# Second chunk's convolution without the wait for the first's offset copy, values copied earlier, fewer filler matmuls, bases third, and a new order of layer 1's norms

**Trace summary.** The page is one execution under the profiler, slowest core; times in us unless marked ns, Lnnn a source line. Parts: engine busy times, 40 slices in busy tenths (PEclk is TensorE's granted clock), DMA queues, the critical chain, the costliest instruction groups (busy, mean ns, idle before and its releaser), DMA issues.

```text
span 140.2 us, 3079 instructions
## 1 busy us (share of the span) xinstructions
PE 121.3 (87%) x1252; PEld 101.7 (72%) x1252; DVE 99.5 (71%) x211; ACT 63.9 (46%) x130; POOL 34.3 (24%) x49
## 2 busy tenths in 40 slices
PE   3999859986899989999899989997879997979770
PEld 3687659975899879997898869775557664647450
DVE  6559996282898398985999379978472879692620
ACT  3979698539945586046952057100400452040100
POOL 8950003209201800018000594050030010111000
PEclk9999986999999999999999999999999999999998
DMA  2930000066899995200000000000000000000033
GB/s 84 237 51 0 0 0 5 0 169 142 194 229 212 219 185 118 64 0 0 0 0 5 0 0 0 0 5 0 2 0 5 5 5 0 0 5 0 8 71 77
DMA packets 8078, 7.34 MB, mean 52 GB/s; under 512 B 4734, under 2 KB 6944, under 8 KB 8064
## 3 DMA queue, kind: packets, MB, share of 16 engines
q1 hardware_dynamic: 7456, 6.62, 21.6%
q10 hardware_dynamic: 608, 0.52, 1.5%
HBM read 2.22 MB, written 0.52 MB: 20 GB/s over the span
## 4 chain that ended last, share of the span: by engine, by line
PE 42%; DVE 29%; issue 12%; ACT 6%; DMA 3%; SPq 3%; POOL 1%; POOLq 1%; DVEq 0%; ACTq 0%
PE bank L1080 9%; DVE part L839 7%; PE bank L1125 6%; PE bank L1068 6%; PE bank L1103 4%; DVE prod L831 4%; DVE vd L951 3%; DMA w_v_s<-in_w_v 3%; PE bank L1245 3%; PE bank L1212 3%; PE bank L1041 2%; DVE part L801 2%; PE bank L1114 2%; DVE pooled L957 2%; DVE bn L671 2%
## 5 line engine op out<-in xcount | busy, mean ns | idle before, releaser
L839 DVE TENSOR_TENSOR part<-vd,bank 128x512 f32<-128x512 f32 (+2 forms) x25 | 19.6, 831 | 13.2 <-PE bank L1114 12.3
L831 DVE TENSOR_TENSOR prod<-hat,prod 128x576 f32<-128x576 f32 (+2 forms) x25 | 21.3, 918 | 3.0 <-ACT hat L563 3.0
L1025 PE MATMUL bank<-ones_r 128*128 128x512 f32 x72 | 19.9, 430 | 2.1 <-POOL w_pair L413 2.1
L1125 PE MATMUL bank<-cst,part 128*128 128x128 f32 x168 | 20.3, 273 | 0.8 <-DVE part L839 0.8
L1125 PEld LDWEIGHTS bank<-cst,part 128*128 128x128 f32 x168 | 18.6, 140 | 1.9 <-DVE part L839 1.7
L1025 PEld LDWEIGHTS bank<-ones_r 128*128 128x128 f32 x72 | 14.5, 208 | 5.2 <-POOL w_pair L413 2.1
L1103 PE MATMUL bank<-cst,prod 128*128 128x128 f32 x144 | 17.4, 272 | 0.8 <-ACT vd L505 0.8
L1103 PEld LDWEIGHTS bank<-cst,prod 128*128 128x128 f32 x144 | 16.1, 140 | 1.2 <-ACT vd L505 0.9
L1080 PE MATMUL bank<-w_cross,g_cross 128*128 128x432 f32 (+1 forms) x90 | 16.7, 337 | 0.3 <-DVE w_cross L814 0.3
L326 POOL TENSOR_TENSOR prod<-prod 128x640 f32<-128x640 f32 (+1 forms) x5 | 6.4, 1274 | 41.5 <-DVE prod L831 41.5
L1080 PEld LDWEIGHTS bank<-w_cross,g_cross 128*128 128x128 f32 x90 | 15.4, 205 | 0.9 <-issue 0.4
(11 more groups left out here) (103 smaller groups left out, 184.9 us busy)
## 6 DMA issues: line engine op xcount, KB each, us to landing
vd<-vd SPq DMA_DIRECT2D x2, 840.0 KB, 9.2
vd<-vd SPq DMA_DIRECT2D x2, 784.0 KB, 14.7
vd<-vd SPq DMA_DIRECT2D x2, 300.0 KB, 4.7
prod<-in_w_off SPq DMA_DIRECT2D x1, 486.0 KB, 5.9
vd<-vd SPq DMA_DIRECT2D x2, 224.0 KB, 4.8
w_s<-in_w SPq DMA_DIRECT2D x4, 72.0 KB, 6.4
wc_s<-in_wc SPq DMA_DIRECT2D x2, 144.0 KB, 4.1
wp_s<-in_wp SPq DMA_DIRECT2D x4, 72.0 KB, 2.4
```

The costliest lines, as they stand in the source:

```text
L831: return nc.vector.tensor_tensor(cells[:, STEP0[i]:STEP0[i] + n], hat[:, c % 2, at + 3:at + 3 + n, 0:ck].rearrange("p d (k s) -> p d k s", ...
L839: return nc.vector.tensor_tensor(to.rearrange("p d (q e) -> p d q e", e=HD), moved_by, weights.unsqueeze(3).to_broadcast([P, n, cx, HD]), ...
L1025: nc.tensor.matmul(ps.rearrange("p (a q) -> p a q", q=P), ones_r[:, :], ones_r[:, :].unsqueeze(1).to_broadcast([P, 4, P]), start=True, sto ...
L1125: last = nc.tensor.matmul(comb_bank[:, j * P:(j + 1) * P], part[:, n % PARTS, d, j * P:(j + 1) * P], ident, start=(m == 0 and d == 0 and j ...
```

**Old kernel.**

| what | value |
|---|---|
| median of 3 runs | 142.0 us (140.74 to 142.09) |
| the profiled execution's own time, and its span | 142.17 us, 140.2 us |
| mean granted TensorE clock of the span | 0.985 |
| busy: TensorE, VectorE, ScalarE, GpSimd | 87%, 71%, 46%, 24% |
| TensorE busy and granted clock, 9.4 to 18.4 us | 7.43 us of 9.0, 1.00 |
| the same, 18.4 to 32 us | 12.16 us of 13.6, 0.87 |
| the same, 44 to 62 us | 17.28 us of 18.0, 1.00 |
| the same, 62 to 80 us | 17.38 us of 18.0, 1.00 |
| the same, 80 to 100 us | 17.80 us of 20.0, 1.00 |
| ScalarE's copy of the second range into `g_pair` (L494) | 16.87 to 17.64 us |
| last step of the output convolution, last result, end | to 135.8, 136.7, 140.2 us |

**Task.**

```python
# GN = group norm over 32 groups, all tensors float32, x is 8 x 64 x 16 x 16
# layer 0: deformable attention with 8 heads and 3x3 taps
v = einsum('oc,nchw->nohw', Wv, GN(x))
offsets = conv3x3(GN(x), off_w) + off_b          # 144 channels: x and y of each tap
aw = sigmoid(conv3x3(GN(x), attn_w) + attn_b)    # 72 channels
# each tap samples v bilinearly at its grid point plus its offset, outside is 0
head_out = einsum('nhckxy,nhkxy->nhcxy', sampled, aw)
x = x + einsum('oc,nchw->nohw', Wo, head_out)
# layer 1: corner pooling
h = GN(x)
pool1 = cummax_down(relu(conv3x3(h, p1_w) + p1_b))
pool2 = cummax_right(relu(conv3x3(h, p2_w) + p2_b))
p_gn1 = GN(conv3x3(pool1 + pool2, p_w)) * p_g + p_b
gn1 = GN(conv1x1(h, c1_w)) * g1_g + g1_b
x = x + relu(conv3x3(relu(p_gn1 + gn1), c2_w) + c2_b)
```

**Change tried.** Four things are changed. The convolution of chunk 1 no longer waits for the copy of chunk 0's offsets, and ScalarE copies the first half of the values ahead of chunk 0's row hats. The filler matmuls ahead of chunk 3 and chunk 4 go from 16 and 10 to 4 and 3. In chunks 2, 3 and 4 the bases are applied third, and row 2's steps last. In layer 1 the norms are done in the order skip 0, pooled 0, skip 1, pooled 1: the affine of skip 0 moves behind the second half's maxima and the pooled statistics of half 0, and the matmuls of the group means move to other taps of the convolutions.

```diff
--- before.py
+++ after.py
@@ -66,8 +66,7 @@
 BASE0 = 16
 CELLS = 21
 GROUPS = ((0, 8, 2), (8, 16, 5))
-APPLY = ((0,), (1,), (2,), (3, 4))
-TERMS = (4, 4, 4, 4, 5)
+APPLY = (((0,), (1,), (2,), (3, 4), ()),) * 2 + (((0,), (1,), (), (3, 4), (2,)),) * 3
 VCOLS = W + 3
 PIECES = (0, 5, VCOLS)
 RANGES = ((0, 4), (4, 9), (9, PW))
@@ -75,12 +74,12 @@
 LOW_TAPS = (0, 2, KS)
 BEFORE = (0, 0, 1, 0, 0)
 BETWEEN = ((0, 2), (0,), (0,), (), ())
-WARM_LOAD, WARM_START, WARM_CHUNK = 11, 26, (0, 0, 0, 16, 10)
+WARM_LOAD, WARM_START, WARM_CHUNK = 11, 26, (0, 0, 0, 4, 3)
 WARM_IN = (5, 4, 0)
 PARTS = 5
 
 
-G0, G_IN, G_C1, G_P, NORMS = 0, 1, 3, 5, 7
+G0, G_IN, G_C1, G_P, NORMS = 0, 1, (3, 5), (4, 6), 7
 
 
 C_GB = 0
@@ -296,8 +295,8 @@
             return ap.rearrange("p (y x) -> p y x", x=W)
 
         def group_stats(s):
-            b, q = {G0: (7, 0), G_IN: (5, 0), G_IN + 1: (4, 0), G_C1: (2, HW), G_C1 + 1: (6, HW), G_P: (0, HW),
-                    G_P + 1: (4, HW)}[s]
+            b, q = {G0: (7, 0), G_IN: (5, 0), G_IN + 1: (4, 0), G_C1[0]: (2, HW), G_C1[1]: (6, HW), G_P[0]: (0, HW),
+                    G_P[1]: (4, HW)}[s]
             return bank[b][:, q:q + 3 * HALF]
 
         def cell_blocks(c, g):
@@ -585,8 +584,8 @@
             sizes_and_modulation(0)
             row_distances(0)
             copy_high(2)
+            copy_values(0)
             row_hats(0)
-            copy_values(0)
             short_of(0)
             steps_x(0)
             copy_values(1)
@@ -623,28 +622,27 @@
                                      bias=b12_s[lo, 0:1]).then_inc(r12_ready, 1)
 
             def affine_c(g):
-                act.wait_ge(norm_ready, g + 2)
+                act.wait_ge(norm_ready, G_C1[g] - 1)
                 for r in range(2):
                     last = nc.scalar.activation(c_aff[:, DUO * g + r, :], pair_banks(C1_BANK[g])[:, r],
-                                                ACT.Identity, bias=ab[:, G_C1 + g, 3, r:r + 1],
-                                                scale=ab[:, G_C1 + g, 2, r:r + 1])
+                                                ACT.Identity, bias=ab[:, G_C1[g], 3, r:r + 1],
+                                                scale=ab[:, G_C1[g], 2, r:r + 1])
                 last.then_inc(caff_ready, 1)
 
             def second_input(g):
                 n = DUO * g
                 act.wait_ge(pre_ready, n + 1)
                 nc.scalar.activation(inner(g2, n, 1)[:, 0], rows_cols(pre[:, n, :]), ACT.Relu,
-                                     bias=ab[:, G_P + g, 3, 0:1]).then_inc(g2_ready, 1)
+                                     bias=ab[:, G_P[g], 3, 0:1]).then_inc(g2_ready, 1)
 
             act.wait_ge(ld_vec, 32)
             act.wait_ge(x1_ready, 1)
             nc.scalar.activation(x1_b, x1[:, :, :], ACT.Identity, bias=vec_s[:, 4:5]).then_inc(x1_b_ready, 1)
             branches(0)
             branches(1)
-            affine_c(0)
-            affine_c(1)
-            second_input(0)
-            second_input(1)
+            for g in range(2):
+                affine_c(g)
+                second_input(g)
             for n in range(1, HALF, 2):
                 act.wait_ge(res_ready, n + 1)
                 for half, rows in enumerate((lo, hi)):
@@ -887,15 +885,17 @@
                 if c == NC - 1:
                     ve.wait_ge(prod_ready, ND * NC)
                     window_test()
-                for m, rows in enumerate(APPLY):
+                for m, rows in enumerate(APPLY[c]):
                     if c and m == 2:
                         residual(c - 1)
-                    apply_steps(rows)
-                if c == NC - 1:
-                    ve.wait_ge(flag_ps, 1)
-                    link(nc.vector.tensor_reduce(vtotal[:, :], bank[1][0:1, 0:2 * NC], AX_X, ALU.add))
-                    nc.vector.tensor_copy(vcount[:, :], vtotal[:, :]).then_inc(flag_sb, 1)
-                apply_bases()
+                    if c == NC - 1 and m == ND - 1:
+                        ve.wait_ge(flag_ps, 1)
+                        link(nc.vector.tensor_reduce(vtotal[:, :], bank[1][0:1, 0:2 * NC], AX_X, ALU.add))
+                        nc.vector.tensor_copy(vcount[:, :], vtotal[:, :]).then_inc(flag_sb, 1)
+                    if rows:
+                        apply_steps(rows)
+                    else:
+                        apply_bases()
 
             def window_test():
                 ve.wait_ge(far_test, NC)
@@ -937,7 +937,7 @@
 
             def c1_stats(g):
                 ve.wait_ge(c_ps, g + 1)
-                norm_stats(G_C1 + g, [pair_banks(C1_BANK[g])[:, r] for r in range(2)])
+                norm_stats(G_C1[g], [pair_banks(C1_BANK[g])[:, r] for r in range(2)])
 
             def reverse(ap):
                 n = ap.ap[-1][1]
@@ -960,16 +960,16 @@
 
             def p_stats(g):
                 ve.wait_ge(p_ps, g + 1)
-                norm_stats(G_P + g, [pair_banks(P_BANK[g])[:, r] for r in range(2)])
+                norm_stats(G_P[g], [pair_banks(P_BANK[g])[:, r] for r in range(2)])
 
             def c1_affine(g):
-                affine(G_C1 + g, DUO, vec_s[:, 2:3], vec_s[:, 3:4], vec_s[:, 1:2])
+                affine(G_C1[g], DUO, vec_s[:, 2:3], vec_s[:, 3:4], vec_s[:, 1:2])
 
             def both_branches(g):
 
-                s = G_P + g
+                s = G_P[g]
                 affine(s, DUO, vec_s[:, 0:1])
-                ve.wait_ge(norm_ready, s - G_C1 + 2)
+                ve.wait_ge(norm_ready, s - 1)
                 ve.wait_ge(caff_ready, g + 1)
                 for r in range(2):
                     nc.vector.scalar_tensor_tensor(pre[:, DUO * g + r, :], pair_banks(P_BANK[g])[:, r],
@@ -989,17 +989,17 @@
 
             c1_stats(0)
             pools(0)
-            group_variance(G_C1)
+            group_variance(G_C1[0])
+            pools(1)
+            p_stats(0)
             c1_affine(0)
-            pools(1)
+            group_variance(G_P[0])
             c1_stats(1)
-            p_stats(0)
-            group_variance(G_C1 + 1)
-            group_variance(G_P)
+            both_branches(0)
+            group_variance(G_C1[1])
             c1_affine(1)
-            both_branches(0)
             p_stats(1)
-            group_variance(G_P + 1)
+            group_variance(G_P[1])
             both_branches(1)
             ve.wait_ge(neg_ready, 1)
             ve.wait_ge(x1_b_ready, 1)
@@ -1061,7 +1061,7 @@
 
                 for ready in (g_high, g_shifted):
                     pe.wait_ge(ready, ranges_for(CHUNKS[c][0] + 2 * b + KS))
-                if c and b == 0:
+                if c > 1 and b == 0:
                     pe.wait_ge(u_ready, c)
                 for i, (x, to, kx) in enumerate(fed_by(c, b)):
                     for t in range(2):
@@ -1117,7 +1117,7 @@
 
             def row_sum(c, m):
 
-                w, nd = CHUNKS[c][1], TERMS[m]
+                w, nd = CHUNKS[c][1], sum(STEPS_X[i][1] for i in APPLY[c][m]) or ND
                 n = ND * c + m
                 pe.wait_ge(part_ready, n + 1)
                 for d in range(nd):
@@ -1252,11 +1252,11 @@
             pe.wait_ge(ld_wp, 64)
             for g in range(2):
                 pe.wait_ge(g1_ready, DUO * (g + 1))
-                branch_conv(g, {4: G_C1} if g else {})
+                branch_conv(g, {4: G_C1[0]} if g else {})
                 skip_conv(g)
             pool_conv(0, {})
-            pool_conv(1, {2: G_C1 + 1, 4: G_P})
-            out_conv(0, {4: G_P + 1})
+            pool_conv(1, {2: G_P[0], 5: G_C1[1]})
+            out_conv(0, {2: G_P[1]})
             out_conv(1, {})
```

**Estimate beforehand.** It took TensorE to bound most of layer 0, pausing on a chain through ScalarE or VectorE. Terms 2.9 + 3.5 + 0.2 + 0.8 = 7.4 us, 7.0 kept, gave 135.0 us, range 133.4 to 137.8.

**Effect.** The kernel now needs 4.1% less time.

The changed kernel takes 135.82 us (median of 4 runs, 135.29 to 136.38), against 142.05 us before (median of 4 runs). The ratio is 0.959, with a 95% interval of 0.950 to 0.968: 6.2 us faster, inside the forecast range and 0.8 us above the forecast 135.0 us.

What follows compares the result with a forecast made beforehand.

Steps and rivals of the forecast that it cites:

- small waits: Across the kernel: waits expected to open elsewhere, for which the sum of 7.4 us was cut to 7.0 us.
- the second chunk's convolution (chunk 1) would begin 1.3 us earlier: Start: ScalarE's copy of the second range, its real input, ended at 17.64 us; 1.3 us of the 2.9 us term.
- the half clock behind TensorE's pause of 1.94 us: Chunk 1's convolution: lower clock after the pause cost about 1.8 us over 13.6 us; 1.6 us of the 2.9 us term.
- the clock would then hold: Start: with 0.6 us of pause left, the clock was expected to hold; goes with 1.6 us of the 2.9 us term.
- the sixteen fillers ahead of chunk 3: Chunk 3: they ran from 74.55 to 78.5 us; with four, the sum starts 2.8 us earlier, a gain of 2.8 us.
- the ten ahead of chunk 4: Chunk 4: the same wait of VectorE for the sums was 0.7 us, bounded by the products; gain 0.7 us.
- the time of the second product: Chunk 3: the first two of five products, which the tap sum needs, were put at 75.3 us; behind the 2.8 us gain.
- The fear that the clock would fall without the fillers: Chunks 3, 4 and layer 1: twice the time per matmul in stretches of some 20 us, ending near 144 us; slower: 0.02.
- Bases third: Applying the bases third hides the second group's return and leaves four terms instead of five last: 0.2 us.
- the second maxima would start 1.1 us earlier: Layer 1: the second maxima start about 1.1 us earlier, but TensorE gets back only about 0.8 us.
- The price put on the late statistics of the second half: Layer 1: skip 1's late affine holds the last pooled statistics, so TensorE gets back only about 0.8 us.
- The copy of the values ahead of the hats: Start: values copied ahead of the hats keep ScalarE from delaying chunk 1's convolution; no size of its own.

**Why the prediction was right, and where its terms missed.**

The kernel went from 142.05 to 135.82 us, and what made the 6.2 us is shown by putting parts back one at a time. The main cause is that TensorE does its real work earlier in three places: at the start the second chunk's convolution no longer waits for a copy that it did not need (with that pause went a stretch of lower clock), the tap sums of chunks 3 and 4 no longer stand behind fillers, matmuls that nobody reads, and in layer 1 the pauses for the group norms became shorter. With the start's wait put back alone the kernel took 139.7 us, with the fillers put back alone 138.5 us, with the old order of norms put back alone 136.7 us, or 1.2 us more than the changed kernel at nearly equal clock; the changed kernel took 135.8 us. In the profiled pair the parts are 1.44 us at the start, 2.91 us in chunks 2 to 4 and 1.37 us in layer 1, 5.72 us of a span that fell by 5.8 us. The forecast was 2.9, 3.7 and 0.8 us, a sum of 7.4 us cut to 7.0. The total came nearer than its terms: the first two were 1.5 and 0.8 us too high, the third 0.6 us too low, and 0.4 us had been taken off for small waits. That they offset each other is in part luck.

The start. The prediction said that the second chunk's convolution (chunk 1) would begin 1.3 us earlier and that the half clock behind TensorE's pause of 1.94 us would go. Both came true: 17.83 instead of 19.03 us, and a granted clock of 1.00 instead of 0.70 at 18.4 to 24 us. Chunk 0's first tap sum came 2.81 us earlier. The step that failed is that the clock would then hold. In the profiled execution it fell to half at 31 to 34 us, nine tap sum matmuls took 2.13 us instead of 1.15 us, and 1.37 us of the lead were gone by chunk 2. That later stretch is not made by the earlier convolution. The kernel with only the wait put back had it too, besides the first one. Two kernels with the changed kernel's instructions up to chunk 3 (one with the fillers put back, one with the old order of norms), and the same two pauses of 0.81 and about 0.86 us, did not have it. The kernel before, with the same two pauses, did not have it in its profiled execution either. What decides whether it comes is not shown.

How much of the start's gain is clock and how much is order? At a mean clock of 0.996 or more, five runs with the start's two edits alone took 139.52 to 139.90 us, against two of 140.26 and 140.95 us before, so about 1 us is the earlier start itself, on few runs. The rest, it seems, is that low clock came less often. Of 24 runs of the kernel before in the two later series, 3 had a mean clock of 0.99 or more, and of 4 with only the wait put back, none; of 30 runs of kernels with the early convolution and no fillers in chunk 0, 15 had. The section "Part 1: The HAM clock gate (the "warmup" mystery)" of the Trainium skill's page "TensorE: Matmul & The Clock Gate" says of the start of a kernel that the window of TensorE's activity monitor runs freely, so that one kernel has a different number of slow matmuls from run to run. The runs here show such a difference in mid-kernel: equal instructions gave 1.15 us in one execution and 2.13 us in another. That the window is the cause is not shown.

The fillers. The prediction put 2.8 us on cutting the sixteen fillers ahead of chunk 3 and 0.7 us on the ten ahead of chunk 4. VectorE's idle time in chunk 3 fell from 3.05 to 0.71 us, a gain of 2.3 us. The mis-sized step is the time of the second product, on which the tap sum waits. The prediction had it 2.1 us behind the start of five, as if all five were equal. The first three are of four steps each and the last two of two, and TensorE, free at 74.3 us, waited for the products until 74.47 us, 2.7 us behind their start. In chunk 4 VectorE's first apply came 4.50 us behind the start of its products before, 4.27 us behind it with the fillers put back, and 3.71 us in the changed kernel. So the fillers gave 0.56 us there against 0.7 us forecast, and the new order of applying 0.23 us. The fear that the clock would fall without the fillers did not come true: from 71 to 94 us it was 1.00 in the profiled execution, with TensorE busy for 20.5 of 23 us, and no run of the changed kernel had a mean clock under 0.983.

Bases third. The prediction gave 0.2 us for applying the bases third instead of last. With the fillers in, that order was worth 0.33 us from chunk 2 to the end of layer 0. Without them it meets a new wait: in chunk 3 the bases wait 0.25 us for GpSimd's sum, which used to be ready in time. From the first apply of chunk 3 to the products of chunk 4 it takes 7.98 us, against 7.64 us with the fillers in. That loss of 0.34 us was not in the prediction; it is already taken off in the fillers' 2.58 us, which are 2.36 us from chunk 3 and 0.56 us from chunk 4, less 0.34.

Layer 1. The prediction gave 0.8 us, the traces 1.37 us. That the second maxima would start 1.1 us earlier was right: TensorE's pause of 1.07 us ahead of the second pooled convolution is gone. The price put on the late statistics of the second half was too high. The last pooled statistics do hold TensorE, by 1.28 us inside the output convolution, but the two pauses of 1.01 and 1.02 us around the output convolution close, and the last group mean is no longer placed behind 32 matmuls: before, it started 1.1 us after its statistics were there, now at once. With the two pauses that opened, the sum is 1.07 + 1.01 + 0.87 - 1.28 - 0.33 = 1.34 us, near the 1.37 us of the traces.

The copy of the values ahead of the hats, named in the prediction as a help, is not on the path: with it put back, the products and the first tap sum kept their times to about 0.1 us, and the kernel took 136.1 us.

What stays open: whether fillers in the two pauses of chunk 0 keep the clock up for certain. With six there, four of four runs had a mean clock of 0.99 or more and took 135.3 us, against three of four and 135.8 us without; that is too few runs to tell it from chance, and the fall of 0.5 us is half of the 1.0 us or more that was expected.

**What to carry to other kernels.**

Fillers that keep TensorE's clock up stand in the queue ahead of real work: compare the end of the last one with the moment at which the inputs of the next real matmul were there. Here 2.6 us were lost that way, and with 19 of 26 fillers gone the clock of that stretch was still 1.00 in the profiled execution. A pause can cost most of its length once more in slow matmuls: in the profiled execution with the pause of 1.94 us back, the convolution started 1.34 us later, and 1.59 us more were gone by chunk 0's tap sum. So take the wait away before filling the pause, and judge a stretch of low clock by several executions, because a single trace shows only where it happened to fall. When a wait is closed, look at who was ready only because of it: here GpSimd's base sum.

**What the hardware showed beyond what was expected.**

Equal instruction streams up to 60 us reached chunk 2 at 60.05 us or at 58.77 us, by one stretch of half clock in chunk 0. Whole runs of one kernel fall apart in the same way: with the fillers of chunks 3 and 4 in, it took 137.61 and 137.65 us at a mean clock of 1.000, and 139.25 and 139.26 us at 0.979. The mean clock does not tell all, as the changed kernel took 136.38 us at 0.983, 135.29 us at 0.995, but both 135.31 and 136.34 us at 0.994. A pause of 1.94 us was followed by a stretch of lower clock (0.70 over 5.6 us) in the traces of the kernel before and of the one with the wait back; the three runs of the kernel before with a mean clock of 0.996 and 0.997 leave no room for it, as 0.70 over 5.6 us alone takes 0.012 off the mean. So it did not always follow. In the same way, pauses of 0.81 and 0.86 us in chunk 0 were followed by half clock in some executions and not in others.
